# A decoder layer on eight cores: TensorE's order of steps per pair of heads, and the query rows' way between two tiles

**Profile.** One profiled execution on the slowest core, in us unless ns is written; L12 is line 12 of the kernel. 1 busy time (PEld: TensorE's weight loads), 2 busy tenths in 40 slices (PEclk: granted clock), 3 DMA queues, 4 the chain that ended last, 5 costly groups with the idle time before them and its releaser, 6 DMA issues.

```text
span 459.5 us, 7214 instructions; the slowest of 8 cores (454.6 to 459.5 us)
## 1 busy us (share of the span) xinstructions
PE 409.9 (89%) x2709; PEld 244.4 (53%) x2709; DVE 364.8 (79%) x410; ACT 325.8 (71%) x475; POOL 174.2 (38%) x139
## 2 busy tenths in 40 slices
PE   5999989656599999999999999999789999999884
PEld 3544334235566666665666666588444444444353
DVE  2795999966898999999999999983677777768133
ACT  2569999689897979797979889603336666675533
POOL 0010098753785366666666666800001111120000
PEclk9999989877599999999999999999979999999978
DMA  7493300713140000101010100994799400000000
GB/s 182 116 278 119 85 0 0 103 36 73 33 122 1 2 23 25 47 1 47 0 49 1 47 1 19 188 149 78 146 130 166 127 1 1 0 3 1 0 1 26
DMA packets 22672, 27.93 MB, mean 61 GB/s; under 512 B 7858, under 2 KB 18099, under 8 KB 22228
## 3 DMA queue, kind: packets, MB, share of 16 engines
q1 hardware_dynamic: 21292, 26.47, 26.3%
q0 software_dynamic: 144, 0.82, 1.1%
q10 hardware_dynamic: 1200, 0.14, 0.2%
HBM read 23.31 MB, written 4.12 MB: 60 GB/s over the span
## 4 chain that ended last, share of the span: by engine, by line
PE 45%; DVE 22%; issue 16%; ACT 7%; POOL 5%; DMA 4%; SPq 0%; DVEq 0%; POOLq 0%; ACTq 0%
PE tiled_ps L1474 8%; DVE weighted L1748 7%; PE pv_ps L1606 6%; PE exp_ps L1572 5%; PE sum_ps L1491 4%; PE in_ps L299 4%; PE max_ps L1538 4%; PE out_ps L1512 3%; DVE h L1771 3%; DVE half L1786 2%; DMA scratch_kd<-kpart 1%; DVE conv_even L750 1%; PE h_ps L1505 1%; DMA w_in<-in_WinT 1%; PE gate_ps L1661 1%
## 5 line engine op out<-in xcount | busy, mean ns | idle before, releaser
L1748 DVE TENSOR_TENSOR weighted<-tiled_ps,duT 128x1024 f32<-128x1024 f32 x112 | 129.9, 1209 | 7.1 <-PE tiled_ps L1474 6.9
L1474 PEld LDWEIGHTS tiled_ps<-ident,decay 128*128 128x128 f32 x888 | 97.3, 142 | 47.4 <-ACT decay L1319 32.8
L1319 ACT ACTIVATE decay<-S,A 128x896 f32<-128x896 f32 x120 | 114.4, 1032 | 2.1 <-DVE duT L858 2.1
L1474 PE MATMUL tiled_ps<-ident,decay 128*128 128x128 f32 x888 | 111.4, 278 | 0.3 <-DVE duT L858 0.3
L1360 ACT ACTIVATE PT<-exp_ps 128x512 f32<-128x512 f32 (+1 forms) x104 | 59.7, 596 | 38.4 <-PE exp_ps L1572 38.0
L1786 DVE TENSOR_REDUCE half<-max_ps 128x1 f32<-128x802 f32 x64 | 61.5, 989 | 18.1 <-PE max_ps L1538 17.0
L1491 PE MATMUL sum_ps<-weighted,Bm 128*2 128x512 f32 x448 | 58.3, 592 | 4.4 <-DVE weighted L1748 4.4
L1404 POOL TENSOR_TENSOR hC<-h,C_spread 128x512 f32<-128x512 f32 x26 | 30.9, 1188 | 56.9 <-DVE h L1771 56.9
L1771 DVE TENSOR_TENSOR_SCAN h<-dA,dBu 128x514 f32<-128x514 f32 x32 | 44.4, 1388 | 1.0
L1181 POOL TENSOR_SCALAR allm<-nmax 128x4 f32<-128x4 f32 x7 | 1.6, 233 | 101.6 <-DVE nmax L1795 101.6
L1606 PE MATMUL pv_ps<-PT,V 128*32 128x256 f32 (+1 forms) x416 | 40.0, 391 | 0.0
(11 more groups left out here) (199 smaller groups left out, 580.0 us busy)
## 6 DMA issues: line engine op xcount, KB each, us to landing
Kg<-scratch_kd SPq DMA_DIRECT2D x24, 200.1 KB
scratch_kd<-kpart SPq DMA_DIRECT2D x6, 384.0 KB, 5.6
B_spread<-scratch_bcd SPq DMA_DIRECT2D x8, 256.0 KB, 3.7
xT<-in_xT_before SPq DMA_DIRECT2D x4, 451.0 KB, 8.4
C_spread<-scratch_bcd SPq DMA_DIRECT2D x7, 256.0 KB, 3.4
mask_first<-in_mask SPq DMA_DIRECT2D x1, 1601.0 KB, 11.8
ctx<-in_ctxT SPq DMA_DIRECT2D x3, 512.0 KB, 10.7
pos_all<-in_kpos SPq DMA_DIRECT2D x1, 800.5 KB, 8.9
```

The source lines that it names most:

```text
L1319: act.activation(E[:, q % EB, d, :], S[:, d, p * SW:(p + 1) * SW], ACT.Exp, scale=A[:, d, n:n + 1]).then_inc(s["exp_done"], 1)
L1474: mm = pe.transpose(tiled[p % TB][:, j, d * P:(d + 1) * P], E[:, (SPANS * n + b * SPANS // NB) % EB, d, at:at + P], keep["ident"][:])
L1748: dve.tensor_tensor(W[:, p % WB], tiled[p % TB][:], duT[:, 2 * i:2 * i + 2, :], ALU.mult).then_inc(s["mult_done"], 1)
```

**Timings so far.**

| | before |
|---|---|
| median of 3 runs | 461.61 us (461.21 to 461.66) |
| profiled execution: time / span | 461.33 / 459.5 us |
| busy in the span: PE, DVE, ACT, POOL | 89%, 79%, 71%, 38% |
| 380 to 400 us: PE, DVE, ACT busy, granted clock | 19.38, 15.29, 13.74 us, 1.00 |
| 320 to 340 us: PE, DVE, ACT busy, granted clock | 15.09, 12.90, 5.49 us, 0.85 |
| row units of the pairs (`max_rows`) start at | 334.57, 348.70, ... 370.71, 381.97, 392.99, 404.25, 414.24 us |
| one step of the split of the maxima on DVE, start to start | 0.2 us |

**Reference program.**

```python
scores = jnp.einsum('bhqd,bhkd->bhqk', Q, K) * scale + bias      # bias by the distance of positions
scores = jnp.where(mask[:, None, :, :] == 0, -jnp.inf, scores)
m = jnp.max(scores, axis=-1, keepdims=True)
e = jnp.exp(scores - m)
attn = e / (1.0 + jnp.sum(e, axis=-1, keepdims=True))
out = jnp.einsum('bhqk,bhkd->bhqd', attn, V)
return out.transpose(0, 2, 1, 3).reshape(b, q_len, DIM) @ W_o.T
```

**Change tried.** TensorE's order is now written out for each pair (`STEPS`: M a ring unit, E a score tile, V a batch of values), with three batches in a pair, each of four or five value tiles, old and new pair alternating; the last pair has seven. Sums over heads and output projections are placed anew in the last pairs. The query rows go straight from `qpart` to `Qg`, in 24 transfers of 16 rows for each group, those of a part as soon as it is rounded. Three small steps that turned a fully masked row's maximum to infinity are replaced by two multiplications in the copy of `rows_out`.

```diff
-        RING_EARLY = UA + 3
-        PV_FIRST, PV_LAST = KT // 2, KT - KT // 2
+        ROW_STEPS, INF_AT = 5, 2.0 ** 28
+        RING_EARLY = UA + 2
+        X_LAST = 9
...
-        def values_at(u, t):
...
-        PV_AT = (1, 3, 5, 7, 9, 11, 12)
+        def batch(u, b):
+            old, new = (PV_LAST if u == U - 1 else PV_MID)[b]
+            old, new = [(u - 1, i) for i in old if u], [(u, i) for i in new]
+            return [x for both in zip_longest(old, new) for x in both if x]
+
+        PV_MID = (((7, 8), (0, 1)), ((9, 10), (2, 3, 4)), ((11, 12), (5, 6)))
+        PV_LAST = (((7, 8, 9), (0, 1)), ((10, 11, 12), (2, 3, 4)), ((), (5, 6)), ((), (7, 8)), ((), (9, 10)),
+                   ((), (11,)), ((), (12,)))
+        STEPS = ["MMMMMMMMMMEMEEMEEMEMEEMVMMVMEMEVEMEEM"] + ["EMEEMEEMVMEMEEEMVMEMEEEMV"] * (U - 3) + [
+            "EMEEEMEMVEMEEEVEEEMEV", "EEEEEVEEEVEEEVVEEVVV"]
...
-            eng.tensor_scalar(allm[:], new, MASKED / 2, 3e38, ALU.is_gt, ALU.mult).then_inc(s["m_step"], 1)
-            eng.tensor_tensor(allm[:], allm[:], allm[:], ALU.mult).then_inc(s["m_step"], 1)
-            eng.tensor_tensor(new, new, allm[:], ALU.add).then_inc(s["m_step"], 1)
...
-                def store_q(g):
-                    m, i = g * DK // G, g % (G // DK)
-                    sp.wait_ge(s["q3_done"], m + 1)
-                    sp.dma_start(scratch["qd"][g].rearrange("j p n -> p j n"),
-                                 qpart[i * HG * HD:(i + 1) * HG * HD, m]).then_inc(q_st[g], 16)
-                def load_q(g):
-                    sp.wait_ge(q_st[g], 16)
...
-                        src = scratch["qd"][g, 0:n].rearrange("j (e h) n -> (j e) h n", h=HG)
-                        sp.dma_start(Qg[g][row:row + n * HD], src).then_inc(q_ld[g], 16)
+                def load_q(g, piece):
+                    m, i = g * DK // G, g % (G // DK)
+                    sp.wait_ge(s[("q1_done", "q2_done", "q3_done")[piece]], m + 1)
+                    for row in Q_ROWS[piece]:
+                        for h in range(HG):
+                            at = i * HG * HD + h
+                            sp.dma_start(Qg[g][row:row + HD, h, :],
+                                         qpart[at:at + HG * (HD - 1) + 1:HG, m, piece, :]).then_inc(q_ld[g], 16)
...
-                store_q(0)
-                store_q(1)
-                load_q(0)
-                store_q(2)
-                store_q(3)
+                for piece in range(len(RUNS)):
+                    load_q(0, piece)
                 for g in range(1, G):
-                    load_q(g)
+                    for piece in range(len(RUNS)):
+                        load_q(g, piece)
                 load_keys(sp, io, Kg, k_ld, scratch, 2)
...
+                    for u in range(U):
+                        t = b = 0
+                        for step in STEPS[u][0 if u else RING_EARLY:]:
+                            if step == "M":
+                                ring(k, masked)
+                                k += 1
+                            elif step == "E":
+                                exp_unit(u, t, masked)
+                                if u == U - 1:
+                                    last_sums(t)
+                                t += 1
+                            else:
+                                for tile in batch(u, b):
+                                    values(*tile)
+                                b += 1
+                        if u == U - 2:
+                            pe.wait_ge(s["a_max"], RING - 1)
+                            head_sum(0)
+                            head_sum(1)
...
-                    dve.tensor_copy(out, pA[k % 2][MAX0:BIAS0, 0, :].rearrange("r (e n) -> r e n", e=HP)).then_inc(
-                        s["a_max"], 1)
+                    dve.tensor_scalar(out, pA[k % 2][MAX0:BIAS0, 0, :].rearrange("r (e n) -> r e n", e=HP), INF_AT,
+                                      1.0 / INF_AT, ALU.mult, ALU.mult).then_inc(s["a_max"], 1)
```

**After the run.** Change in run time: +5.3%.

| | before | changed |
|---|---|---|
| median | 461.41 us (4 runs, 460.49 to 461.66) | 486.25 us (4 runs, 485.12 to 500.17) |
| ratio, 95% interval | | 1.0533 (1.0504 to 1.0562), slower |
| profiled execution: time / span of core 0 | 461.33 / 456.3 us | 500.17 / 486.0 us |
| core 0: first maximum on TensorE | 322.36 us | 333.50 us |
| core 0: maxima written to `Qg`, pair by pair | 333.27, 346.68, 357.71, 368.69, 379.94, 390.96, 402.21, 412.19 | 345.38, 359.09, 368.32, 405.14, 415.08, 425.02, 434.96, 443.94 |

In the profiled execution of the changed kernel (500.17 us; the other three took 485.12 to 487.16) cores 6 and 7 ran at a lower clock and took 498.4 and 493.7 us, so rows are read from core 0 of both kernels, which was not disturbed in that way (its span was 486.0 us, in another execution 481.7), and differences of medians are good to about 1 us.

What follows compares the result with a forecast made beforehand. TensorE was taken to set the pace in the attention over pairs of heads (19.4 of 20 us busy). Sum: 461.6 - 5.3 (middle pairs) - 2.2 (last pair) + 3.2 (query issues) - 0.6 (steps) = 456.7 us, range 452.8 to 460.5.

Steps and rivals of the forecast that it cites:

- The price of an issue: Sync queue, group 0's 24 query issues: 0.33 us for a small one, from 317.89, so the last is out at 325.8.
- the dear case of the forecast: Sync queue: issues cost 0.48 us each, as nine longer ones did, putting the first maximum 6.6 us later.
- The other groups' 72 issues end near 351, ahead of their use.: Sync queue, query rows of the groups after group 0: issued by about 351, before they are used; no cost counted.
- The first group's issues by themselves: Sync queue ahead of the first maximum: group 0's 24 issues make it 3.2 us later, all on the path.
- each batch of values costs TensorE 0.24 us beyond its columns: Middle pairs of heads: seven batches become three, 4 x 0.24 = 0.96 us a pair, 5.8 us in six pairs.
- three steps fewer: Three steps of 0.2 us each dropped: 0.6 us returned, set against the query's later arrival.
- VectorE would eat part of the gain: Six middle pairs: VectorE, about 9 us of work in a pair of 11 us, comes near, so 5.3 us counted, not 5.8.
- The end: Last pair of heads: loses six batches and two turns, 2.2 us gained.
- The way in which the kernel was said to turn slower: Issues of 0.48 us, and waits for VectorE and ScalarE after long batches leaving 3 us of gain: 464.6 us; slower 0.11.

**Why the prediction was wrong.**

The forecast was 456.7 us, a gain of about 5; measured were 486.25, a loss of 25. The main cause of the loss: the 96 transfers of 8 KB hold the sync queue for 62 us, 0.63 us from one issue to the next, and what TensorE needs stands in that queue. With this way of the query and everything else as before the kernel took 497.4 us; with the new order and the shorter split of the maxima, the query going by device memory as before, it took 450.2, against 462.3 for the kernel before beside them.

1. **The price of an issue was wrong: 0.33 us assumed, 0.63 measured.** The forecast took its price from a transfer of the ones rows into a key tile. Its 24 issues for the first group of heads were to end at 325.8 us; on core 0 they ended at 332.3. The first maximum came 11.1 us later than before in place of 3.2. The prices at hand in the trace of the kernel before (core 0; least, median and largest in ns) went from one to three:

```profile
L955 SPq DMA_DIRECT2D Kg<-scratch_kd x24: 331/420/1509, 288.1 to 332.7; - x24
L958 SPq DMA_DIRECT2D Kg<-in_ones x4: 257/270/272, 292.6 to 333.5; - x4
L1205 SPq DMA_DIRECT2D scratch_qd<-qpart x4: 580/610/671, 317.2 to 321.5; - x4
L1213 SPq DMA_DIRECT2D Qg<-scratch_qd x12: 332/421/600, 319.6 to 326.0; - x12
L1221 SPq DMA_DIRECT2D Qg<-in_ones x4: 722/738/902, 292.9 to 295.4; - x4
```

   The key transfers move 200 KB each for 0.42 us, the ones into a query tile 12 KB for 0.74, the stores out of `qpart` took 0.61. Size doesn't order them. The new transfers read `qpart` and write `Qg`; the three lines that touch these tiles said 0.42 to 0.74 us, and none of them went from one tile to the other, so the page could bound the price but not give it. Even the dear case of the forecast, 0.48 us, was too cheap.

2. **The step that failed worst: "The other groups' 72 issues end near 351, ahead of their use."** It asked only when the query rows themselves are used. They were in time. But behind them in the same queue stood the keys of the third and fourth group (groups 2 and 3) and the selection matrix `sel`, without which ScalarE can't copy a finished pair's values out of PSUM; they were issued at 379 us and later where the kernel before issued them from 326.5 on, and the selection matrix landed at 395.7. ScalarE waited 24.3 us for it, TensorE stood 23.6 us, and the interval between two pairs' rows was 36.8 us instead of 9.9. With all 96 transfers kept, but group 2's keys issued ahead of the last 72 of them and the matrix and group 3's keys ahead of the last 48, the kernel took 461.6 us: this one step was worth 24.7 us, as much as the net loss of 24.8.

3. **The first group's issues by themselves: 3.2 us forecast, 9.8 measured.** With the first group's rows going by device memory again as well, the other 72 transfers staying, it took 451.8 us, 9.8 us less again. So the two places of the queue, 24.7 and 9.8 us, account for 34.5 us; the new way of the query, with everything else as before, cost 497.4 - 462.3 = 35.2 us.

4. **That each batch of values costs TensorE 0.24 us beyond its columns: right in kind, a little small for the gain.** A turn is eight value instructions. A batch of two turns took 1.00 us and one of three 1.43, where each turn had been a batch of its own of 0.57 us. A middle pair went from 11.1 to 9.94 us, 1.2 us less, where 0.96 was forecast (and 0.9 counted). Part of the rest is a wait: in the kernel before TensorE waited 1.7 us over four pairs for GpSimd's split of the maxima, and with three steps fewer that wait is gone. The Trainium skill (TensorEngine Tiling (Array Packing), Key Properties) says that a change of tiling mode drains TensorE; the trace agrees in so far as a turn that followed another of its kind took 0.43 us, and one between full-array instructions 0.57.

5. **That VectorE would eat part of the gain: it did not.** With the new order, and the query by device memory, TensorE was busy 20.0 of the 20 us from 360 to 380 and from 380 to 400, VectorE 16.8 and 16.7. The first interval between two pairs' rows grew, from 13.4 to 14.2 us. The six others gave 7.5 us, where 5.3 was counted.

6. **The end, 2.2 us shorter by forecast, was 2.0 to 2.1 shorter;** the size was met. The three steps fewer were to return 0.6 us. With the new order, and the query by device memory, it took 9.8 us from the first maximum to the first rows of maxima for 10.9 before, but 24.0 to the second rows for 24.3, so most of that was lost again in the first pair. All in all order and steps were counted at 8.1 us and are worth 12.1 by the medians (10.0 by the rows of core 0 behind the first maximum; the other 2 us were not traced).

The way in which the kernel was said to turn slower, dearer issues ahead of the first maximum together with waits after long batches, for 464.6 us, was only half met (by its own terms, 24 issues of 0.48 us from 317.89 and 1.6 us of landing, the first maximum comes 6.2 us later and not the 6.6 it used): the issues were dearer still, the long batches caused no wait, and the larger hole was elsewhere.

The Trainium skill (DMA: Bandwidth & Descriptors, Rules for kernel authors) tells authors to coalesce many small transfers, as below 64 KB one pays mostly overhead. The traces agree: 96 transfers of 8 KB held the queue 62 us, where 16 transfers of 32 to 96 KB brought the same rows to the same place by way of device memory in 9.

**What to carry to other kernels.**

Count issues and multiply by the price of a transfer that touches the same tiles in the same shape; where none has that form, work out the forecast with the dearest of the near ones too, not only with the cheapest on the page. Then read the queue down, not only to the transfers you changed: a queue issues in order, so the cost of a burst falls on whatever stands behind it, here loads that the change had not touched. Issue what others wait for first; the same burst cost 24.7 us less when only its place in the queue changed.

**What the runs showed of the hardware.**

- An issue on the sync queue had a price by its form, not its size: 0.27 us for three key rows of ones (37.5 KB), 0.42 for 200 KB of keys and for 32 to 96 KB of query rows out of device memory (medians; single ones of the latter took 0.33 to 0.60), 0.59 (0.63 with the gap) for 8 KB from one SBUF tile to another, 0.61 for 96 KB of query parts to device memory, 0.74 for 12 KB of ones into a query tile. What in the form sets it was not tried.
- The transfers themselves were not slow: the first maximum started 1.2 us after the last of 24 issues had ended, and during the burst the DMA engines were busy 5% of the time. The Trainium skill (DMA: Bandwidth & Descriptors, Issuing engines are not separate DMA queues) calls the sequencer's time to start a transfer usually small relative to the transfer. Here it was not small: 0.59 us of issue, with at most 1.8 us from the start of the last issue to the first maximum, and the issuing set the pace.
- While TensorE stood, its clock fell to 0.50 (380 to 400 us), the lower of its two levels, 1.2 of 2.4 GHz. Its work after the hole began at that level: 0.94 on average from 400 to 420, 1.00 from 420 on. The first hole did the same: from 330 to 334 us the clock was 0.50, and the first four instructions of the maxima took 1.50 us, where they took 0.85 in the kernel before. What the lower clock cost the whole kernel was not measured.
